# Causal and class attention on eight cores: the order of scores, values and maximum matmuls in TensorE's class steps

## The chip, the cores and the metric

The kernel runs on the 8 NeuronCores of one Trainium2 chip. Each core takes half of one sequence's query tiles; no data goes between cores during the launch. The metric is the device time of the slowest core, in microseconds (us), as the median of several executions.

## The reference

Two attentions are computed on the layer-normed input and added to it. The input is x of shape (4, 2048, 256), with 16 heads of 16 channels.

```
xn  = layernorm(x)
out = x + attn(xn) + ffn(xn)

attn: q, k = split(xn @ W_attn.T); v = xn                    # causal
      att = softmax(where(tril, q k^T / 4, -inf))
      y = (beta*att + alpha*softmax(1e4*I) - gamma*softmax(1e4*tril)) @ v

ffn:  q, k, v = xn @ W_qkv
      sim = mean over heads of cos(q_token, guide), scaled to 0..1
      pos = sim > 0.9
      each token attends to the 5 register tokens and the tokens of its own class (pos / not pos);
      the 5 register tokens take the mean of both classes' results
      out = result @ W_proj + b_proj
```

The first is called the causal attention below, the second the class attention.

## The kernel before, in words

The work of a core is staged as follows. `prepare` reads and norms the input, and begins the similarity. `attend` then projects queries and keys (the "jobs"), splits them into three bf16 parts that are stored and loaded again as operands, and runs the attention: first four groups of four heads of the causal attention, then four groups of the class attention. A group has two blocks of 512 queries (units i = 0 and 1); a class group has between them a unit for the register tokens (REG_UNIT) that is one step long.

A unit goes over its keys in tiles of 128, one tile a step. For step s the engines do this:

- TensorE makes four scores (line 1095, one head each: 128 keys by 512 queries) in a ring of three PSUM banks. ScalarE turns each into exponentials in `prob` (line 1207).
- Two steps later (LAG = 2) TensorE multiplies the four heads' exponentials by the values and adds them up in `o_ps` (line 1123). This is the event "pv", called the values here. For the register unit it is cut in four quarters (line 1117).
- The exponentials need each query's maximum score, which has to be known before the unit starts. So the maxima of later units are made ahead, in items (line 1048): two matmuls, for two heads at 64 rows of the array each, write 2 x 512 scores into a slot; VectorE reduces the slot to maxima (line 1277). There are two slots, of two PSUM banks each, used in turn.
- The slots also serve other small work, each called a slot user here: `reg_item` (line 1065, the maxima of the register queries, four column blocks), `reg_turn` (line 1071), `turn_max` (line 1058, a unit's packed maxima transposed, to be loaded as operand rows by SyncE's queue), and `turn_o` (lines 1170 and 1167, a finished output block transposed). Behind the last item of a unit VectorE packs its maxima (lines 1262 to 1266), which the `turn_max` one step later waits for.

The order of all this is not chosen by a scheduler at run time. `attend_plan` writes one list of events, and each engine walks through it in that order and issues its own part. A slot user has the number k; for it TensorE waits until VectorE has read the slot user k - 2:

```python
                if kind in kind_slots and event[1] >= 2:
                    pe.wait_ge(slot_used, event[1] - 1)
```

In a causal step the items are placed by a running estimate of the engines' times (`Pace`). In a class step they are placed by the number of the score: `share` items belong to the step, two in nearly all until the items are used up. Half of them stand behind score 0 and half behind score 2. Behind the last score come the values of two steps ago, then the other slot users of the step (`reg_item`, `reg_turn`, `turn_o`, `turn_max`). In a step without items the values stand already behind the third score. In the step behind the register unit's, the register unit's four quarters stand behind the four scores.

Of the kernel before, what the change touches and what calls it, by code (L numbers as in the profile page):

```python
# [31 lines left out]
HG = 4  # L32
GPB = H // HG
# [14 lines left out]
LAG = 2  # L48
PRING = 4
BUFS = 3  # L50
CAUSAL, CLASS = 0, 1
REG_UNIT = -1
# [630 lines left out]
def attend_plan():  # L683

    units, steps, last_step, first_step = [], [], {}, {}
    for n in range(2 * GPB):
        for i in (0, 1) if n // GPB == CAUSAL else (0, REG_UNIT, 1):
            u = len(units)
            units.append((n, i))
            first_step[u] = len(steps)
            count = 1 if i == REG_UNIT else (8 * (i + 1) if n // GPB == CAUSAL else TILES)
            steps += [(u, j) for j in range(count)]
            last_step[len(steps) - 1] = u  # L700
    stream, seen = [], set()
    for u, (n, i) in enumerate(units):
        if i == REG_UNIT:
            continue
        items = []
        for a in range(HG // 2):
            for t in range(4):
                keys = 2 * P * (4 * i + t + 1) if n // GPB == CAUSAL else T
                for kb in range(-(-keys // QB)):
                    w = min(QB, keys - kb * QB)  # L710
                    items.append((u, a, t, kb, w, n // GPB == CAUSAL and kb * QB + w == keys))
        for x, item in enumerate(items):
            stream.append(item + (x == len(items) - 1, n not in seen))
            seen.add(n)
    weight = np.cumsum([0] + [2 * item[4] for item in stream])

    def step_weight(s):
        u, j = steps[s]
        n, i = units[u]
        return 0 if i == REG_UNIT else HG * (QB - low(n, i, j))  # L720

    done_at = np.cumsum([0] + [step_weight(s) for s in range(len(steps))])
    end_of = {}
    for x, item in enumerate(stream):
        if item[6]:
            end_of[item[0]] = x + 1
    events, k, at, turns = [], 0, 0, []
    pace = Pace()

    def put_item():  # L730
        nonlocal k, at
        events.append(("item", k) + stream[at])
        columns, last = 2 * stream[at][4], stream[at][6]
        pace.slot(k, columns / 2400, columns / 960 + 0.07 + 0.8 * last)
        k, at = k + 1, at + 1
        return stream[at - 1][0] if stream[at - 1][6] else None

    def take_turns():
        nonlocal k, turns
        for u in turns:  # L740
            events.append(("turn_max", k, u))
            pace.slot(k, 0.06, 0.2)
            k += 1
        turns = []


    after = {SPLITS[FIRST - 1]: ["load"], ("x", 11, 1): ["dots2"], VALUE_JOBS[0]: ["norms2"], ("x", 15, 1): ["dots3"],
             VALUE_JOBS[1]: ["norms3"], VALUE_JOBS[2]: ["terms", "reuse"], ("mean",): ["edges"],
             SPLITS[FIRST + 2]: ["ends"], SPLITS[FIRST + 3]: ["classes"], SPLITS[FIRST + 4]: ["key_classes"],
             SPLITS[FIRST + 5]: ["query_classes"]}  # L750
    credit = 0.0
    for job in range(len(JOBS)):
        names = after.get(JOBS[job], ())
        events.append(("job", job))
        events += [(name,) for name in names]
        if job + 1 >= ITEMS_FROM:
            credit += JOB_COST - (SPLIT_COST if JOBS[job] in SPLIT_NUMBER else 0)
            credit -= sum(EVENT_COST.get(name, 0) for name in names)
        while credit > 0:
            credit -= ITEM_COST * stream[at][4] / QB  # L760
            u = put_item()
            take_turns()
            turns = [u] if u is not None else []
    take_turns()
    last_unit = len(units) - 1
    for pos in range(len(steps) + LAG + 2):
        packed, quarters, valued = [], [], False
        if 0 <= pos - LAG < len(steps) and units[steps[pos - LAG][0]][1] == REG_UNIT:
            quarters = [("pv", pos - LAG, x) for x in range(4)]
        if pos < len(steps):  # L770
            u, j = steps[pos]
            n, i = units[u]
            most = int(np.searchsorted(weight, min(done_at[pos + 1] + AHEAD, weight[-1])))
            least = max([0] + [x for later, x in end_of.items() if first_step[later] - 4 <= pos])
            share = max(0, max(most, least) - at)
            width = QB if i == REG_UNIT else QB - low(n, i, j)
            for h in range(1 if i == REG_UNIT else HG):
                events.append(("exp", pos, h))
                pace.exp(width)
                if quarters:  # L780
                    events.append(quarters.pop(0))
                elif h == 2 and not share and pos >= LAG:
                    events.append(("pv", pos - LAG, 3))
                    valued = True
                if n // GPB == CAUSAL:

                    if at < most and pace.read[k % 2] <= pace.tensor:
                        packed.append(put_item())
                elif h % 2 == 0:
                    for _ in range(share if i == REG_UNIT else share - share // 2 if h == 0 else share // 2):  # L790
                        packed.append(put_item())
            while at < least:
                packed.append(put_item())
        if 0 <= pos - LAG < len(steps):
            if not valued:
                events += quarters if units[steps[pos - LAG][0]][1] == REG_UNIT else [("pv", pos - LAG, 3)]
                v, jv = steps[pos - LAG]
                pace.values(QB if units[v][1] == REG_UNIT else QB - low(*units[v], jv))
        if pos < len(steps):
            if n // GPB == CLASS and i == 0 and 1 <= j <= KBLOCKS:  # L800
                events.append(("reg_item", k, n, j - 1))
                pace.slot(k, 0.28, 0.6)
                k += 1
            if n // GPB == CLASS and i == 0 and j == KBLOCKS + 2:
                events.append(("reg_turn", k, n))
                k += 1
        if pos - LAG - 1 in last_step:
            events.append(("turn_o", k, last_step[pos - LAG - 1]))
            pace.slot(k, 0.43, 0.7)
            k += 1  # L810
        take_turns()
        turns = [u for u in packed if u is not None]

        for x, t in enumerate(FIN_ORDER[0:4]):
            for kind, j in (("fin_turn", 6 + 2 * x), ("fin_out", 7 + 2 * x)):
                if pos == first_step[last_unit] + j:
                    events.append((kind, k, t))
                    k += 1
    pending = []
    for t in FIN_ORDER[4:8]:  # L820
        pending.append(("fin_out", t))
        events.append(("fin_turn", k, t))
        k += 1
        if len(pending) > 1:
            events.append((pending[0][0], k, pending.pop(0)[1]))
            k += 1
    events.append((pending[0][0], k, pending[0][1]))
    assert at == len(stream) and not turns
    return units, steps, first_step, last_step, events


def low(n, i, j):

    return P * (j // 2 - 4 * i) if n // GPB == CAUSAL and j >= 8 * i else 0


def attend(nc, sems, ins, ops, parts, masks, spl, similar, sim, nonreg, xn_t, prob, v_a, v_f, base, y_f, y_reg, out,
# [3 lines left out]


    units, steps, first_step, last_step, events = attend_plan()
    MAIN = [u for u, (_, i) in enumerate(units) if i != REG_UNIT]
    ROWS_DMA = 16 * 2 * HG
# [675 lines left out]
```

## Time and profile before

| | |
|---|---|
| time, median of 3 runs | 856.72 us (856.31 to 858.37) |
| span of the profiled execution, slowest core | 852.8 us |
| spans of the 8 cores | 848.2 to 852.8 us |
| TensorE, matmuls in flight | 792.7 us (93%) |
| VectorE busy | 597.2 us (70%) |
| ScalarE busy | 518.6 us (61%) |
| GpSimd busy | 61.3 us (7%) |
| granted TensorE clock, mean of the span | 0.974 |

The span is the time from the first to the last instruction of a core in one profiled execution. The device time has some work before and after it, so the profiled execution's own time lies near the median above, 3.9 us over the span. Matmuls are pipelined: a matmul's record covers its flight, and overlaps the next one's. The cost of a matmul is therefore read from the start of one to the start of the next, not from its length. The causal attention's steps run until 465.3 us of the span, the class attention's from there on; items are made until 782.8 us.

### The profile page before, as it was taken

To read this page: it belongs to the slowest core of one execution; us is meant where nothing else is said; L and a number is where in the kernel's file an instruction comes from. 1 tells how busy PE (TensorE), PEld (TensorE's weight loads), DVE (VectorE), ACT (ScalarE), POOL (GpSimd) and SP (SyncE) were. 2 spreads that over 40 slices of the span, in tenths; PEclk is the share of its full clock that TensorE was granted. 3 is DMA by queue.
4 is the path that set the end of the run, shared out by engine and by line. 5 is a ranking of instruction groups with operands and counts; after the bars stand their busy time and mean duration, and the time that the engine had idled before them with its cause. 6 is when DMAs were issued, how large, how long until landed. Compare 5 with 4: busy or idle time off the path is not lost.

```text
span 852.8 us, 13261 instructions; the slowest of 8 cores (848.2 to 852.8 us)
## 1 busy us (share of the span) xinstructions
PE 792.7 (93%) x5246; PEld 254.3 (30%) x5246; DVE 597.2 (70%) x751; ACT 518.6 (61%) x1023; POOL 61.3 (7%) x60
## 2 busy tenths in 40 slices
PE   5998789958799999999999999999999999999997
PEld 2363233522232332332322223222322223222333
DVE  3973066836668688788787987899788987897012
ACT  1243211313377777677787776777677776777883
POOL 0642000014300000000000000000000000000000
PEclk9999989987889999999999999999999999999999
DMA  7825800837570240510601500070000000000001
GB/s 203 286 100 112 148 1 1 135 81 168 130 134 1 48 66 1 87 32 1 118 1 23 96 1 2 2 116 2 2 1 2 1 2 2 1 1 1 3 16 35
DMA packets 26774, 46.09 MB, mean 54 GB/s; under 512 B 6392, under 2 KB 17152, under 8 KB 26392
## 3 DMA queue, kind: packets, MB, share of 16 engines
q1 hardware_dynamic: 26712, 45.25, 25.3%
q8 instruction: 41, 0.67, 0.4%
q14 instruction: 21, 0.17, 0.1%
HBM read 32.23 MB, written 10.51 MB: 50 GB/s over the span
## 4 chain that ended last, share of the span: by engine, by line
PE 69%; DVE 9%; ACT 6%; issue 3%; DMA 3%; SPq 1%; POOL 1%; ACTq 0%; DVEq 0%; POOLq 0%
PE att_score L1095 22%; PE att_o_ps L1123 21%; PE att_slot L1048 13%; DVE att_part_max L1277 6%; ACT prob L1207 4%; PE att_score L598 3%; PE att_score L581 2%; DMA ops_qt<-q_parts 1%; PE att_slot L1052 1%; PE att_slot L1170 1%; PE att_score L575 1%; PE att_slot L1160 1%; PE att_score L1099 1%; PE att_score L1086 1%; DMA q_parts<-prob 1%
## 5 line engine op out<-in xcount | busy, mean ns | idle before, releaser
L1277 DVE TENSOR_REDUCE att_part_max<-att_slot 128x2 f32<-128x1024 f32 (+1 forms) x416 | 474.8, 1180 | 122.0 <-PE att_slot L1048 76.5
L1207 ACT ACTIVATE prob<-att_score 128x512 f32<-128x512 f32 (+3 forms) x900 | 448.3, 554 | 150.2 <-PE att_score L1095 114.0
L1095 PE MATMUL att_score<-ops_qt,ops_kt 124*128 124x512 bf16 (+3 forms) x896 | 285.4, 365 | 4.8 <-ACT prob L1207 4.0
L1048 PE MATMUL att_slot<-ops_kt,ops_qt 58*128 58x512 bf16 (+1 forms) x832 | 159.5, 381 | 15.5 <-DVE att_part_max L1277 8.4
L1095 PEld LDWEIGHTS att_score<-ops_qt,ops_kt 124*128 124x128 bf16 x896 | 73.4, 97 | 238.1 <-ACT prob L1207 170.6
L1123 PE MATMUL att_o_ps<-prob,v_f 128*17 128x512 f32 x1024 | 134.5, 598 | 0.0
L1048 PEld LDWEIGHTS att_slot<-ops_kt,ops_qt 58*128 58x128 bf16 x832 | 39.7, 93 | 144.8 <-issue 76.5
L1123 PE MATMUL att_o_ps<-prob,v_a 128*17 128x512 f32 (+3 forms) x768 | 80.6, 491 | 0.0
L598 PE MATMUL att_score<-prob,w_f 128*128 128x512 f32 x48 | 30.6, 772 | 10.0 <-ACTq L625 10.0
L323 PE MATMUL cls_bank<-ops_kt,w_p 128*128 128x512 f32 x64 | 32.3, 660 | 7.9 <-DMA ops_kt<-in_x_t 6.9
L619 DVE TENSOR_TENSOR prob<-att_score,prob 128x512 f32<-128x512 f32 x24 | 16.6, 691 | 29.2 <-ACT prob L611 23.9
L626 ACT CAST prob<-prob 128x512 bf16<-128x512 f32 x24 | 14.8, 618 | 33.7 <-DVE prob L619 33.7
L611 ACT CAST prob<-att_score 128x512 bf16<-128x512 f32 x24 | 14.0, 584 | 34.0 <-PE att_score L598 27.0
L581 PE MATMUL att_score<-ops_kt,w_p 128*128 128x512 f32 x64 | 31.3, 632 | 2.6 <-ACTq L625 2.6
L633 POOL TENSOR_TENSOR prob<-prob 128x512 bf16<-128x512 f32 x24 | 28.0, 1166 | 69.7 <-ACT prob L626 62.3
L1190 ACT ACTIVATE ops_qt<-att_score 128x512 f32<-128x512 f32 x16 | 9.6, 597 | 33.4 <-PE att_score L581 33.4
L1387 DVE RECIPROCAL att_inv<-att_slot 128x16 f32<-128x16 f32 (+1 forms) x20 | 4.8, 240 | 33.1 <-PE att_slot L1170 31.6
L1099 PE MATMUL att_score<-mask_exp,ident_bf 128*128 128x128 bf16 x128 | 26.4, 224 | 0.0
L1123 PEld LDWEIGHTS att_o_ps<-prob,v_f 128*17 128x17 f32 x1024 | 17.0, 95 | 30.0 <-ACT prob L1207 23.7
L598 PE MATMUL att_score<-prob,w_a 128*128 128x512 f32 x48 | 22.3, 607 | 1.2 <-PEq L219 1.2
L604 ACT COPY v_f<-att_score 128x512 f32<-128x512 f32 x8 | 4.7, 587 | 29.3 <-PE att_score L575 29.3
L323 PEld LDWEIGHTS cls_bank<-ops_kt,w_p 128*128 128x128 f32 x64 | 13.0, 210 | 27.0 <-issue 16.8
(153 smaller groups left out, 419.9 us busy)
## 6 DMA issues: line engine op xcount, KB each, us to landing
ops_kt<-in_x_t SPq DMA_DIRECT2D x16, 512.0 KB, 7.9
k_parts<-prob SPq DMA_DIRECT2D x32, 192.0 KB, 3.3
ops_kt<-k_parts SPq DMA_DIRECT2D x16, 384.0 KB
ops_kt<-k_parts SPq DMA_DIRECT2D x16, 256.0 KB
q_parts<-prob SPq DMA_DIRECT2D x16, 192.0 KB, 3.1
ops_qt<-q_parts SPq DMA_DIRECT2D x16, 192.0 KB
prob<-in_x_own SPq DMA_DIRECT2D x1, 2048.0 KB, 16.5
ops_kt<-k_parts SPq DMA_DIRECT2D x16, 128.0 KB
```

Of the source, the lines that this page charges most:

```text
L323: mm = nc.tensor.matmul(out[:, :], w_c[:, k, m * P:(m + 1) * P], xb[blk][:, k, :], start=(k == 0), stop=(k == KC - 1))
L581: mm = nc.tensor.matmul(out, similar["w_c"][:, k, m * P:(m + 1) * P], similar["xb"][blk][:, k, :], start=(k == 0), stop=(k == KC - 1))
L598: mm = nc.tensor.matmul(out, w[:, k, at:at + P], tokens, start=(k == 0), stop=(k == KC - 1))
L619: nc.vector.tensor_tensor(spl["rest"][:, s % REST_RING, :], bank, spl["split"][:, s % SPLIT_RING, high, :], ALU.subtract).then_inc(spl["re ...
L626: nc.scalar.copy(spl["split"][:, s % SPLIT_RING, 1, :], spl["rest"][:, s % REST_RING, :])\
L633: nc.gpsimd.tensor_tensor(spl["split"][:, s % SPLIT_RING, low, :], spl["rest"][:, s % REST_RING, :], spl["split"][:, s % SPLIT_RING, 1, :] ...
L1048: mm = nc.tensor.matmul(slots[k % 2][:, par, 0:w], qt[n % BUFS][rows, h, q0:q0 + P], kt[n % BUFS][rows, h, kb * QB:kb * QB + w], start=Tru ...
L1095: mm = nc.tensor.matmul(score[:, e % SRING, lo:QB], kt[n % BUFS][0:ROWS, h, j * P:(j + 1) * P], qt[n % BUFS][0:ROWS, h, i * QB + lo:(i + 1 ...
L1099: mm = nc.tensor.matmul(score[:, e % SRING, lo:lo + P], const["ident_bf"][:, :], const["mask_exp"][:, :], start=False, stop=True)
L1123: mm = nc.tensor.matmul(o_ps[32 * h:32 * h + VW, lo:QB], v[:, j, h0 + h, :], prob[:, s % PRING, h, lo:QB], start=(j == 0), stop=(s in last ...
L1207: nc.scalar.activation(prob[:, s % PRING, h, lo:QB], score[:, e % SRING, lo:QB], ACT.Exp, scale=SCALE).then_inc(exp_done, 1)
L1277: nc.vector.tensor_reduce(maxima[:, :, a, t, kb:kb + 1], slots[k % 2][:, :, 0:w], AX.X, ALU.max)\
```

## The change

The change touches two conditions of `attend_plan`, and by them only the class attention's steps. The values of a class step now always stand behind its third score. Its items all stand behind its fourth score (in the register unit's step behind its only one, as before). Where the step has other slot users, those follow directly behind the items, since the values no longer stand between.

```diff
                 if quarters:
                     events.append(quarters.pop(0))
-                elif h == 2 and not share and pos >= LAG:
+                elif h == 2 and (not share or n // GPB == CLASS) and pos >= LAG:
                     events.append(("pv", pos - LAG, 3))
                     valued = True
                 if n // GPB == CAUSAL:

                     if at < most and pace.read[k % 2] <= pace.tensor:
                         packed.append(put_item())
-                elif h % 2 == 0:
-                    for _ in range(share if i == REG_UNIT else share - share // 2 if h == 0 else share // 2):
+                elif h == (0 if i == REG_UNIT else HG - 1):
+                    for _ in range(share):
                         packed.append(put_item())
```

TensorE's order in a class step with a `turn_max` behind it, before. (L1095 is a score, L1048 x2 one item's pair, L1123 the values, L1058 the `turn_max`.)

```order
L1095 MATMUL att_score<-ops_qt,ops_kt 128x512
L1048 MATMUL att_slot<-ops_kt,ops_qt 128x512 x2
L1095 MATMUL att_score<-ops_qt,ops_kt 128x512 x2
L1048 MATMUL att_slot<-ops_kt,ops_qt 128x512 x2
L1095 MATMUL att_score<-ops_qt,ops_kt 128x512
L1123 MATMUL att_o_ps<-prob,v_f 17x512 x4
L1058 MATMUL att_slot<-shapes,att_packed 32x128
L1095 MATMUL att_score<-ops_qt,ops_kt 128x512
```

The same step now:

```order
L1095 MATMUL att_score<-ops_qt,ops_kt 128x512 x3
L1123 MATMUL att_o_ps<-prob,v_f 17x512 x4
L1095 MATMUL att_score<-ops_qt,ops_kt 128x512
L1048 MATMUL att_slot<-ops_kt,ops_qt 128x512 x4
L1058 MATMUL att_slot<-shapes,att_packed 32x128
L1095 MATMUL att_score<-ops_qt,ops_kt 128x512 x3
```

The two items' pairs stand together (x4) behind the fourth score and directly before the `turn_max`; the values moved from behind the fourth score to before it. A step without `turn_max` has the same order less that row.

TensorE's order around a step with a `reg_item` (L1065) and a `turn_o` (L1170), before:

```order
L1095 MATMUL att_score<-ops_qt,ops_kt 128x512
L1048 MATMUL att_slot<-ops_kt,ops_qt 128x512 x2
L1095 MATMUL att_score<-ops_qt,ops_kt 128x512 x2
L1048 MATMUL att_slot<-ops_kt,ops_qt 128x512 x2
L1095 MATMUL att_score<-ops_qt,ops_kt 128x512
L1123 MATMUL att_o_ps<-prob,v_f 17x512 x4
L1065 MATMUL att_slot<-ops_kt,ops_qr 32x512 x4
L1170 MATMUL att_slot<-shapes,att_o_sb 128x128 x4
L1095 MATMUL att_score<-ops_qt,ops_kt 128x512
```

The same step now:

```order
L1095 MATMUL att_score<-ops_qt,ops_kt 128x512 x3
L1123 MATMUL att_o_ps<-prob,v_f 17x512 x4
L1095 MATMUL att_score<-ops_qt,ops_kt 128x512
L1048 MATMUL att_slot<-ops_kt,ops_qt 128x512 x4
L1065 MATMUL att_slot<-ops_kt,ops_qr 32x512 x4
L1170 MATMUL att_slot<-shapes,att_o_sb 128x128 x4
L1095 MATMUL att_score<-ops_qt,ops_kt 128x512 x3
```

Four slot users (two items, `reg_item`, `turn_o`) now follow one another without scores or values between them.

TensorE's order in a step with the register unit's quarters (L1117 x16 is one quarter), before:

```order
L1095 MATMUL att_score<-ops_qt,ops_kt 128x512
L1117 MATMUL att_o_ps<-prob,v_f 17x8 x16
L1048 MATMUL att_slot<-ops_kt,ops_qt 128x512 x2
L1095 MATMUL att_score<-ops_qt,ops_kt 128x512
L1117 MATMUL att_o_ps<-prob,v_f 17x8 x16
L1095 MATMUL att_score<-ops_qt,ops_kt 128x512
L1117 MATMUL att_o_ps<-prob,v_f 17x8 x16
L1048 MATMUL att_slot<-ops_kt,ops_qt 128x512 x2
L1095 MATMUL att_score<-ops_qt,ops_kt 128x512
L1117 MATMUL att_o_ps<-prob,v_f 17x8 x16
L1170 MATMUL att_slot<-shapes,att_o_sb 128x128 x4
L1095 MATMUL att_score<-ops_qt,ops_kt 128x512
```

The same step now:

```order
L1095 MATMUL att_score<-ops_qt,ops_kt 128x512
L1117 MATMUL att_o_ps<-prob,v_f 17x8 x16
L1095 MATMUL att_score<-ops_qt,ops_kt 128x512
L1117 MATMUL att_o_ps<-prob,v_f 17x8 x16
L1095 MATMUL att_score<-ops_qt,ops_kt 128x512
L1117 MATMUL att_o_ps<-prob,v_f 17x8 x16
L1095 MATMUL att_score<-ops_qt,ops_kt 128x512
L1117 MATMUL att_o_ps<-prob,v_f 17x8 x16
L1048 MATMUL att_slot<-ops_kt,ops_qt 128x512 x4
L1170 MATMUL att_slot<-shapes,att_o_sb 128x128 x4
L1095 MATMUL att_score<-ops_qt,ops_kt 128x512 x3
```

The items that stood between the quarters and the scores are behind the last quarter, directly before the `turn_o`.

## Rows read from the trace of the kernel before

**Rows 1.** The page, first line.
```profile
span 852.8 us, 13261 instructions; the slowest of 8 cores (848.2 to 852.8 us)
```

**Rows 2.** Busy time by engine over the class steps with pairs: PE, PEld, DVE, ACT, POOL, clock, DMA.
```profile
465.35:782.75 317.40, 314.86 (x2378) 80.02 (x2379) 271.91 (x298) 235.54 (x439) 0.72 (x1) 1.00 0.10 17
```

**Rows 3.** Timeline of TensorE, one plain step: start us, length us, engine, line, what, count.
```profile
560.77 0.39 PE L1095 MATMUL att_score<-ops_qt,ops_kt 124*128 124x512 bf16 x1
561.09 0.39 PE L1048 MATMUL att_slot<-ops_kt,ops_qt 58*128 58x512 bf16 x2
561.41 0.61 PE L1095 MATMUL att_score<-ops_qt,ops_kt 124*128 124x512 bf16 x2
561.95 0.39 PE L1048 MATMUL att_slot<-ops_kt,ops_qt 58*128 58x512 bf16 x2
562.27 0.39 PE L1095 MATMUL att_score<-ops_qt,ops_kt 124*128 124x512 bf16 x1
562.59 1.05 PE L1123 MATMUL att_o_ps<-prob,v_f 128*17 128x512 f32 x8
563.58 0.39 PE L1095 MATMUL att_score<-ops_qt,ops_kt 124*128 124x512 bf16 x1
```

**Rows 4.** Timeline, TensorE and VectorE, two pairs in a row in the projection stage.
```profile
143.92 0.60 PE L1048 MATMUL att_slot<-ops_kt,ops_qt 58*128 58x512 bf16 x4
...
144.35 1.23 DVE L1277 TENSOR_REDUCE att_part_max<-att_slot 128x2 f32<-128x1024 f32 x1 [2.32 <-PE att_slot L1048]
...
144.46 0.28 PE L1052 MATMUL att_slot<-mask_max,ident_bf 128*128 128x128 bf16 x2
```

**Rows 5.** Timeline, VectorE and ScalarE, the plain step of rows 3.
```profile
561.25 2.16 ACT L1207 ACTIVATE prob<-att_score 128x512 f32<-128x512 f32 x4 [0.65 <-PE att_score L1095]
...
561.52 2.36 DVE L1277 TENSOR_REDUCE att_part_max<-att_slot 128x2 f32<-128x1024 f32 x2 [0.45 <-PE att_slot L1048]
```

**Rows 6.** Timeline, TensorE and VectorE, three slot users in a row.
```profile
115.33 0.39 PE L1048 MATMUL att_slot<-ops_kt,ops_qt 58*128 58x512 bf16 x2
115.44 0.69 DVE L1277 TENSOR_REDUCE att_part_max<-att_slot 128x2 f32<-128x512 f32 x1 [4.45 <-PE att_slot L1052]
...
116.19 0.39 PE L1048 MATMUL att_slot<-ops_kt,ops_qt 58*128 58x512 bf16 x2 [0.46 <-DVE att_part_max L1277]
```

**Rows 7.** Timeline of TensorE, register items and the output's turn.
```profile
566.27 0.40 PE L1065 MATMUL att_slot<-ops_kt,ops_qr 128*32 128x512 bf16 x4
566.60 0.39 PE L1095 MATMUL att_score<-ops_qt,ops_kt 124*128 124x512 bf16 x1
...
569.77 0.66 PE L1170 MATMUL att_slot<-shapes,att_o_sb 128*128 128x128 f32 x4
570.26 0.38 PE L1095 MATMUL att_score<-ops_qt,ops_kt 124*128 124x512 bf16 x1
```

**Rows 8.** Timeline of VectorE, the pack of a unit's maxima between reductions.
```profile
492.25 2.36 DVE L1277 TENSOR_REDUCE att_part_max<-att_slot 128x2 f32<-128x1024 f32 x2 [0.45 <-PE att_slot L1048]
...
495.27 1.22 DVE L1277 TENSOR_REDUCE att_part_max<-att_slot 128x2 f32<-128x1024 f32 x1
```

**Rows 9.** Timeline of TensorE, the maxima's turn and the score behind it.
```profile
497.11 0.28 PE L1058 MATMUL att_slot<-shapes,att_packed 128*32 128x128 f32 x1
497.23 0.38 PE L1095 MATMUL att_score<-ops_qt,ops_kt 124*128 124x512 bf16 x1
```

**Rows 10.** Timeline of TensorE, first score, first quarter and end of a quarter step.
```profile
516.88 0.39 PE L1095 MATMUL att_score<-ops_qt,ops_kt 124*128 124x512 bf16 x1
517.75 0.38 PE L1117 MATMUL att_o_ps<-prob,v_f 128*17 128x8 f32 x32 [0.48 <-ACT att_o_sb L1215]
...
521.09 0.38 PE L1095 MATMUL att_score<-ops_qt,ops_kt 124*128 124x512 bf16 x1
```

**Rows 11.** Busy time by engine around a fall of the clock, columns as in rows 2.
```profile
198.70:205.50 6.80, 4.21 (x17) 1.36 (x15) 5.68 (x11) 3.02 (x5) 3.47 (x3) 1.00 0.48 121
205.50:209.00 3.50, 3.29 (x5) 1.20 (x5) 0.90 (x3) 0.00 (x0) 0.00 (x0) 0.51 0.89 264
```

## The prediction

> **What bounds the kernel now.** I read the page for the span [rows 1], then the busy times of the stretch that the change touches [rows 2]: the steps of the class attention in which maximum matmuls are still made, 465.35 to 782.75 us. There TensorE has a matmul in flight for 314.9 of 317.4 us, VectorE works 271.9, ScalarE 235.5, DMA has a share of 0.10, and the granted clock is 1.00, the 2.4 GHz level. So TensorE sets the pace. The timeline of one plain step [rows 3] shows what it spends: the next step's first score starts 2.81 us after this one's (560.77 to 563.58). The reader is to see that cost hangs on who follows whom. Two scores in a row and then a pair take 0.54 us (561.41 to 561.95), one score and a pair 0.32, so a score behind a score costs 0.22 and one behind which another kind follows 0.32: each change of kind costs some 0.1 us. A pair of maximum matmuls costs 0.32 before a score, the four value matmuls 0.99. Two pairs in a row, then a matmul of another kind, took 0.54 (143.92 to 144.46, [rows 4]): the first pair costs 0.22 when a pair follows.
>
> The second thing to see is the ring of two PSUM slots. Everything the code counts with k (item, reg_item, reg_turn, turn_max, turn_o) takes the next slot, and TensorE waits for VectorE to have read slot k-2. VectorE starts its reduction 0.43 us after the pair's start (561.09 to 561.52), and two reductions in a row take 2.36 us [rows 5]; one alone takes 1.23 (144.35, again 0.43 behind its pair, [rows 4]). Where three slot users stand in a row, the wait is in the trace [rows 6]: the pair at 115.33 is followed by the next only at 116.19, after 0.46 us of idle time put down to VectorE, whose reduction of slot k-2 ran from 115.44 for 0.69, to 116.13. In the steps of now this wait is absent, because the two pairs are 0.86 us apart and scores and values (0.32 + 0.99) stand between the second pair and whatever slot comes after: 2.4 us after the first pair.
>
> **The change part by part.** It adds and removes no instruction; it moves them on TensorE (and ScalarE's copy of o_ps ahead of the fourth exponential in the few steps that have it). Of the 132 class steps, 106 have two pairs: 74 plain, 12 with a register item (R) behind, 4 with register item and turn of the output (RT), 4 with reg_turn, 6 with turn_max, 3 with the one-column-block turn_o of the register unit, 3 with the quarters of the register unit's values and a turn_o. The other 26 are untouched in order.
>
> *Plain step.* New order: score, score (0.22 each), score (0.32), values (0.99), score (0.32), pair (0.22), pair (0.32): 2.60 us by TensorE alone, two changes of kind fewer. Now the ring: call a the start of the first pair. VectorE reads both by a + 0.43 + 2.36 = a + 2.79; from the end of a reduction to the waiting matmul I take 0.06 us (116.13 to 116.19, [rows 6]). So the next step's second pair can't start before a + 2.85, and if it starts g behind its own first pair, with 2.38 us of TensorE from second pair to next first pair, the period is 2.38 + g and 2.38 + 2g = 2.85: g = 0.23, period 2.61. That is 0.20 less than 2.81; 74 x 0.20 = **-14.8 us**. Bounds: no wait, 0.21 a step (-15.5); the wait exposing the whole weight load too, some 0.1, 0.10 a step (-7.4). I take 0.20, since the 0.06 of [rows 6] holds for a matmul that waited, its weight load included.
>
> ScalarE doesn't take over: four exponentials take 2.16 us [rows 5]; the fourth score starts 1.74 us into the step, and its exponential is done by 1.74 + 0.43 + 0.60 = 2.8, while the third score of the next step (2.61 + 0.43) is the first that needs its bank.
>
> *Third slot user behind two pairs.* This is what the change puts in place of the cover. TensorE reaches it at a + 0.54, but slot k-2 is the first pair's: read at a + 0.43 + 1.23, so it starts at a + 1.72. That is 1.18 us in which TensorE is idle, and the scores of the next step are queued behind. Nothing on TensorE can pass it. From that slot's user to the next a are its own length and 2.06 us (0.22 + 0.22 + 0.32 + 0.99 + 0.32).
> - R: 1.72 + 0.33 (566.27 to 566.60) + 2.06 = 4.11, against 3.02 now (563.58 to 566.60, [rows 3, 7]): 12 x 1.09 = **+13.1**.
> - RT: the turn waits for the second pair's reduction, a + 2.85, then 0.49 and 2.06: 5.40, against 3.66 (566.60 to 570.26): 4 x 1.74 = **+7.0**.
> - reg_turn: 1.72 + 0.12 + 2.06 = 3.90 against 2.93, both with turn_max's length for its like [rows 9]: 4 x 0.97 = **+3.9**.
> - The register unit's turn_o, a single small transpose, by the same rows: 3 x 0.97 = **+2.9**.
> - turn_max: VectorE packs the maxima between the last reduction of a unit and the next; the next starts 0.66 us later (492.25 + 2.36 = 494.61 to 495.27, [rows 8]). So in the step behind, the first reduction starts at 2.79 + 0.66 - 2.61 = a + 0.84, not 0.43, ends at 2.06, and turn_max starts at 2.12: step 4.30 against 2.93: 6 x 1.37 = **+8.2**.
> - The quarter steps: four times score and quarter (0.32 + 0.31) = 2.52, then 1.72 + 0.49: 4.73. Now 4.21, of which 0.48 is a wait for the copy of o_ps [rows 10]; with two pairs and a score between the last values and the first quarter that wait goes. 3 x 0.52 = **+1.6**.
> - The last turn_max (step 205, whose pairs are in step 204) is reached 2.6 us after a, while the pack ends at 2.79 + 0.66 and it starts at 3.5: **+1.0**.
>
> Sum: -14.8 + 13.1 + 7.0 + 3.9 + 2.9 + 8.2 + 1.6 + 1.0 = **+22.9 us**. Beside the profiled span of 852.8 that is a span of 875.7; the median of the runs shown lies 3.9 above the span, so 856.7 + 22.9 = 879.6, given as **879.5 us**. SyncE's queue is not moved past anything of weight: the turn's row loads start up to 1.4 us later, and the unit that needs them begins seven steps on. The operands' loads are issued by the step's first score and are two groups ahead.
>
> The Trainium skill speaks for the change in "TensorEngine Tiling (Array Packing)", Tiling Modes: a change of tiling mode drains the array. The 0.1 us per change of kind in [rows 3] fits it; by that rule alone the sum would be the first rival's. Its "Perfetto Trace Analysis", Matmuls, speaks against: independent matmul groups should rotate through PSUM banks so that reading one overlaps the next; two slots can't do that for three users in a row, and by it the result is the forecast's.
>
> **Rivals.**
> 1. *Only the changes of kind count*: the third slot user does not wait because its slot was read in time. Then all 106 steps save 0.21 and the quarter steps 0.48 more: -23.7, 833 us. For it: TensorE is the bound in every row of the stretch. Against: it needs a reduction of 1.23 us to be over within 0.54 us of its matmul. The point from which it decides: a mean stall under 0.45 us in the 32 steps with a third user makes the change break even (14.8 / 32); I work out 1.2. Chance 0.05.
> 2. *The clock falls too.* In the four runs of R steps (3 x 4.11 + 5.40 = 17.7 us each) TensorE has nothing in flight for 4 x 1.1 + 0.7 = 5.1 us, so is busy 71%. In [rows 11], behind a stretch at the upper level with TensorE 62% busy (4.21 of 6.8 us), it fell to 1.2 GHz for 3.5 us; the 99% of [rows 2] holds the upper level, and 71% lies between. If it falls twice in each run, half of the 3.5 us is lost each time: 4 x 2 x 1.75 = +14, 893.6 us. The skill's "TensorE: Matmul & The Clock Gate", Part 1, has activity hold the clock up. Chance 0.08.
> 3. *The plain steps gain nothing*: the wait of the second pair feeds back, VectorE's 2.79 + 0.06 = 2.85 becomes the period, above 2.81. For it: the margin is 0.02 us. Against: the first pair isn't held by it. +37.7 + 3.0 = 897 us. Chance 0.03.
> 4. *Waits half as long as worked out*, through overlaps that I don't see: +37.7/2 - 14.8 = +4, 861 us. Chance 0.04. That the order isn't changed as said is excluded by the listing of the engine's instructions.
>
> **How the numbers follow.** The forecast has 0.80; its own range is 875 (waits 10% smaller, all of the 0.21 gained) to 887 (gain of 0.10). The range given, 869 to 890, reaches beyond it part of the way to the fourth and the second rival. About 0.3% (2.6 us) is what a measurement of this kernel can tell from no change. Faster: rival 1 and a little, 0.06; same 0.02; slower 0.92.
>
> **What would show it.** In the timeline after, a plain step of 2.61 us whose four maximum matmuls stand in one row; an idle time of about 1.1 us on TensorE in front of every register item (16), turn_max (6), reg_turn (4) and turn_o, put down to VectorE's maximum reduction; R steps of 4.1 us; the stretch 22 us longer; granted clock 1.00 in it; all before 465 us as it was. Wrong if those idle times are missing or under half a microsecond, if the plain step isn't near 2.6, or if the clock falls.

## The result, and the profile after

The changed kernel takes 883.4 and 881.4 us, against 856.6 us of the kernel before (856.3 to 858.4 over four runs): a ratio of 1.0297, 95% interval 1.0274 to 1.0321, which is 25.4 us more. Two further runs of the changed kernel, at 902 and 904 us, had one die at a lower clock and are left out, as are such runs from the ratios and such cores from the spans below. The forecast was 879.5.

The page's first lines, of the slowest core (core 1):

```profile
span 881.6 us, 13261 instructions; the slowest of 8 cores (868.4 to 881.6 us)
...
PE 783.4 (89%) x5246; PEld 254.0 (29%) x5246; DVE 596.9 (68%) x751; ACT 518.7 (59%) x1023; POOL 61.2 (7%) x60
```

The stretch of the changed steps, in the columns of [rows 2]. It was 317.40 us and is 342.95, 25.6 more; TensorE's time with matmuls in flight fell from 314.9 to 302.4, that of the others is the same to 3 us. So no engine got more to do: TensorE waits.

```profile
467.80:810.75 342.95, 302.40 (x2382) 79.44 (x2380) 269.75 (x297) 235.53 (x439) 0.72 (x1) 0.99 0.09 16
```

What TensorE waited for in that stretch (engine and line, for what; us in total, times, longest). Before, there was one such wait of 0.4 us for line 1277 here; now there are 36 ahead of slot users other than items, 40.2 us together:

```profile
PE att_slot L1065 <- DVE att_part_max L1277: 17.3, 16, 1.1
PE att_slot L1058 <- DVE att_part_max L1277: 9.0, 6, 1.5
PE att_slot L1170 <- DVE att_part_max L1277: 6.3, 7, 1.1
PE att_slot L1071 <- DVE att_part_max L1277: 4.3, 4, 1.1
PE att_slot L1167 <- DVE att_part_max L1277: 3.3, 3, 1.1
```

The timeline of a plain step, the counterpart of [rows 3] and [rows 5]: 497.91 to 500.54 is 2.63, and its neighbours are 2.59 and 2.60. The four maximum matmuls stand in one row. VectorE's two reductions begin 0.43 us behind the pair's start (499.97 to 500.40), after an idle time of VectorE of only 0.24 us.

```profile
497.91 0.82 PE L1095 MATMUL att_score<-ops_qt,ops_kt 124*128 124x512 bf16 x3
...
498.67 1.05 PE L1123 MATMUL att_o_ps<-prob,v_f 128*17 128x512 f32 x8
...
499.65 0.39 PE L1095 MATMUL att_score<-ops_qt,ops_kt 124*128 124x512 bf16 x1
...
499.97 0.64 PE L1048 MATMUL att_slot<-ops_kt,ops_qt 58*128 58x512 bf16 x4
...
500.40 2.36 DVE L1277 TENSOR_REDUCE att_part_max<-att_slot 128x2 f32<-128x1024 f32 x2 [0.24 <-PE att_slot L1048]
...
500.54 0.82 PE L1095 MATMUL att_score<-ops_qt,ops_kt 124*128 124x512 bf16 x3
```

A step with a reg_turn: the pairs start at 493.51, VectorE's first reduction at 493.94, and the third slot user only at 495.22, 1.71 us behind the first pair. One reduction takes 1.23 us ([rows 4]), so the first slot had been read at 495.17. All that follows on TensorE is pushed back.

```profile
493.51 0.64 PE L1048 MATMUL att_slot<-ops_kt,ops_qt 58*128 58x512 bf16 x4
...
493.94 2.36 DVE L1277 TENSOR_REDUCE att_part_max<-att_slot 128x2 f32<-128x1024 f32 x2 [0.24 <-PE att_slot L1048]
...
495.22 0.27 PE L1071 MATMUL att_slot<-shapes,att_reg_packed 128*2 128x128 f32 x1 [1.07 <-DVE att_part_max L1277]
...
495.33 0.81 PE L1095 MATMUL att_score<-ops_qt,ops_kt 124*128 124x512 bf16 x3
```

Steps with register item and turn_o, and with register item alone, to be read against [rows 7]. The register item starts 1.71 us behind the pairs in both, the turn of the output another 1.13 us later, behind the second reduction (478.54 - 475.70 = 2.84). The scores from 479.12 take 1.42 us to the values, the values 1.84 to the next score, where the same work takes 0.75 and 0.98 from 484.75 on: in the first of the two the clock is at half.

```profile
475.70 0.61 PE L1048 MATMUL att_slot<-ops_kt,ops_qt 58*128 58x512 bf16 x4
477.41 0.40 PE L1065 MATMUL att_slot<-ops_kt,ops_qr 128*32 128x512 bf16 x4 [1.11 <-DVE att_part_max L1277]
478.54 0.78 PE L1170 MATMUL att_slot<-shapes,att_o_sb 128*128 128x128 f32 x4 [0.73 <-DVE att_part_max L1277]
479.12 1.49 PE L1095 MATMUL att_score<-ops_qt,ops_kt 124*128 124x512 bf16 x3
480.54 1.91 PE L1123 MATMUL att_o_ps<-prob,v_f 128*17 128x512 f32 x8
482.38 0.39 PE L1095 MATMUL att_score<-ops_qt,ops_kt 124*128 124x512 bf16 x1
482.70 0.61 PE L1048 MATMUL att_slot<-ops_kt,ops_qt 58*128 58x512 bf16 x4
484.41 0.40 PE L1065 MATMUL att_slot<-ops_kt,ops_qr 128*32 128x512 bf16 x4 [1.11 <-DVE att_part_max L1277]
484.75 0.82 PE L1095 MATMUL att_score<-ops_qt,ops_kt 124*128 124x512 bf16 x3
485.50 1.05 PE L1123 MATMUL att_o_ps<-prob,v_f 128*17 128x512 f32 x8
486.48 0.39 PE L1095 MATMUL att_score<-ops_qt,ops_kt 124*128 124x512 bf16 x1
```

The granted clock around it, in the columns of [rows 2]: 1.00, then 3.5 us at the lower level (0.51), then 1.00 again. Ahead of the fall TensorE had matmuls in flight for 1.56 of 3.4 us.

```profile
475.50:478.90 3.40, 1.56 (x12) 0.57 (x12) 2.77 (x3) 0.80 (x2) 0.00 (x0) 1.00 1.12 138
478.90:482.40 3.50, 3.50 (x15) 0.64 (x13) 0.93 (x3) 1.57 (x3) 0.72 (x1) 0.51 0.99 165
482.40:486.50 4.10, 2.99 (x25) 0.65 (x21) 2.95 (x3) 1.87 (x4) 0.00 (x0) 1.00 0.46 81
```

Such falls come one to three times per core in the stretch, each in or just behind a step with register item and turn_o: 20 falls in the 32 runs of register-item steps (four runs on each of eight cores), never two in one run. In the kernel before there is none in this stretch (clock 1.00, [rows 2]). On the core with one fall the stretch is 339.6 us, on the five with three it is 342.9: 1.65 us each, so an estimated 338.0 without any. Of the 25.4 us, then, 20.6 are the new order in the stretch, up to 5 the clock, and 0.9 the last turn_max behind it (step 205 takes 3.25 us, 2.08 before, of which step 206 gives 0.32 back, 1.95 in place of 2.27). That is 1.1 us more than the times differ by, and the part ahead of the stretch isn't the same from core to core and run to run (here core 1 enters the stretch at 467.8 us, core 0 at 466.2).

### The profile page after: what moved, and what is told of

Read it like the earlier page. It is cut to its first block, busy times and chain, and to the rows that moved or that the text cites. A ratio compares the mean times of both kernels' runs of the same rounds, so it can differ in the third digit from the quotient of the medians.

```text
span 881.6 us, 13261 instructions; the slowest of 8 cores (868.4 to 881.6 us)
## 1 busy us (share of the span) xinstructions
PE 783.4 (89%) x5246; PEld 254.0 (29%) x5246; DVE 596.9 (68%) x751; ACT 518.7 (59%) x1023; POOL 61.2 (7%) x60
## 4 chain that ended last, share of the span: by engine, by line
PE 66%; DVE 10%; ACT 6%; issue 4%; DMA 3%; SPq 2%; POOL 1%; ACTq 0%; DVEq 0%; POOLq 0%
PE att_score L1095 22%; PE att_o_ps L1123 21%; PE att_slot L1048 11%; DVE att_part_max L1277 8%; ACT prob L1207 4%; PE att_score L598 2%; PE att_score L581 2%; DMA ops_qt<-q_parts 1%; PE att_slot L1170 1%; DMA q_parts<-prob 1%; PE att_slot L1052 1%; PE att_score L575 1%; PE att_slot L1160 1%; PE att_score L1086 1%; PE att_score L1099 1%
## 5 line engine op out<-in xcount | busy, mean ns | idle before, releaser
L1095 PE MATMUL att_score<-ops_qt,ops_kt 124*128 124x512 bf16 (+3 forms) x896 | 269.0, 366 | 4.8 <-ACT prob L1207 4.2
L1048 PE MATMUL att_slot<-ops_kt,ops_qt 58*128 58x512 bf16 (+1 forms) x832 | 142.2, 379 | 15.2 <-DVE att_part_max L1277 9.8
L1095 PEld LDWEIGHTS att_score<-ops_qt,ops_kt 124*128 124x128 bf16 x896 | 75.5, 98 | 247.3 <-ACT prob L1207 191.8
L1123 PE MATMUL att_o_ps<-prob,v_f 128*17 128x512 f32 x1024 | 136.8, 607 | 0.0
L1123 PE MATMUL att_o_ps<-prob,v_a 128*17 128x512 f32 (+3 forms) x768 | 80.6, 491 | 0.0
L1048 PEld LDWEIGHTS att_slot<-ops_kt,ops_qt 58*128 58x128 bf16 x832 | 36.7, 93 | 108.9 <-issue 63.4
L323 PE MATMUL cls_bank<-ops_kt,w_p 128*128 128x512 f32 x64 | 35.0, 706 | 8.6 <-DMA ops_kt<-in_x_t 7.7
L619 DVE TENSOR_TENSOR prob<-att_score,prob 128x512 f32<-128x512 f32 x24 | 16.6, 691 | 29.3 <-ACT prob L611 24.2
L626 ACT CAST prob<-prob 128x512 bf16<-128x512 f32 x24 | 14.8, 618 | 32.7 <-DVE prob L619 32.7
L1123 PEld LDWEIGHTS att_o_ps<-prob,v_f 128*17 128x17 f32 x1024 | 17.1, 95 | 51.3 <-issue 47.9
L1065 PE MATMUL att_slot<-ops_kt,ops_qr 128*32 128x512 bf16 x64 | 6.4, 390 | 17.3 <-DVE att_part_max L1277 17.3
```

Of the source, the lines that this page charges most:

```text
L323: mm = nc.tensor.matmul(out[:, :], w_c[:, k, m * P:(m + 1) * P], xb[blk][:, k, :], start=(k == 0), stop=(k == KC - 1))
L619: nc.vector.tensor_tensor(spl["rest"][:, s % REST_RING, :], bank, spl["split"][:, s % SPLIT_RING, high, :], ALU.subtract).then_inc(spl["re ...
L626: nc.scalar.copy(spl["split"][:, s % SPLIT_RING, 1, :], spl["rest"][:, s % REST_RING, :])\
L1048: mm = nc.tensor.matmul(slots[k % 2][:, par, 0:w], qt[n % BUFS][rows, h, q0:q0 + P], kt[n % BUFS][rows, h, kb * QB:kb * QB + w], start=Tru ...
L1095: mm = nc.tensor.matmul(score[:, e % SRING, lo:QB], kt[n % BUFS][0:ROWS, h, j * P:(j + 1) * P], qt[n % BUFS][0:ROWS, h, i * QB + lo:(i + 1 ...
L1123: mm = nc.tensor.matmul(o_ps[32 * h:32 * h + VW, lo:QB], v[:, j, h0 + h, :], prob[:, s % PRING, h, lo:QB], start=(j == 0), stop=(s in last ...
```

## The experiments

Two theories stood against each other at the start. The **ring theory** is the prediction's: each slot user waits for the reduction of the one two before, and whatever follows two adjacent pairs is uncovered. Its rival says that the loss lies in the place of the pairs, or is a property of each step that does not depend on its neighbours. A third question was whether the clock falls because of TensorE's idle time. Beside the ratios the length of the stretch (first score of step 96, the first class step, to first score of step 205) is given, read from the cores' traces. It is 317.4 us on all eight cores of the kernel before.

**Other slot users ahead of the pairs.** The order of the change is kept, but register items, reg_turn, turn_o and turn_max are issued behind the values:

```diff
                 if quarters:
                     events.append(quarters.pop(0))
...
                     valued = True
+                if early and h == 2:
+                    others()
...
-        take_turns()
-        turns = [u for u in packed if u is not None]
+        if early:
+            turns, held = held, [u for u in packed if u is not None]
+        else:
+            turns, held = held + [u for u in packed if u is not None], []
```

(`early` is true in a class step of a main unit; `others()` issues what stood at the end of the step; through `held`, turn_max comes one step later.)

> The order of the change is kept (three scores, values, fourth score, both pairs), but the other slot users (register items, reg_turn, turn_o, turn_max) stand directly behind the values, ahead of the fourth score, and turn_max one step later than now. Ring theory (a third slot user behind two pairs waits for the first pair's reduction, which is the whole loss): no wait of 1.1 us is left; 74 plain steps and the 13 with reg_turn, turn_max or the small turn_o save 0.20 each, register-item steps cost 3.1 (VectorE bound) against 3.02, the quarter steps save 0.65: -18 us, 838 us, faster than both kernels, ratio 0.979. Rival (the loss lies in the position of the pairs behind the fourth score, whatever follows them): it stays near the changed kernel, 875 to 882 us, ratio 1.02 to 1.03.

Ratio 0.988, interval 0.975 to 1.001; the cores' spans are 834 to 842 us against some 850 before. The stretch is 304.8 us on all eight cores, 12.6 less than before and 38 less than the changed kernel. The register item now follows the values without a wait:

```profile
467.55 1.05 PE L1137 MATMUL att_o_ps<-prob,v_f 128*17 128x512 f32 x8
...
468.42 0.40 PE L1079 MATMUL att_slot<-ops_kt,ops_qr 128*32 128x512 bf16 x4
...
468.75 0.39 PE L1109 MATMUL att_score<-ops_qt,ops_kt 124*128 124x512 bf16 x1
...
469.07 0.93 PE L1062 MATMUL att_slot<-ops_kt,ops_qt 58*128 58x512 bf16 x4
```

The ring theory holds, and the rival does not: the pairs stand where they stood in the changed kernel, and the loss is gone. The size was missed by 5 us. The timeline of the steps behind a unit's last item tells most of it. VectorE, busy for 2.36 us of a 2.6 us step, gets the pack (0.65 us) as well; its reductions are late for the next step, and the pair behind turn_max waits 0.46 us. I had counted these six as plain steps of 2.6; with turn_max they take 3.23, 3.7 us together. The four steps behind a group's last register item take 2.90, another 1.2. Here VectorE is the bound.

```profile
488.78 0.22 DVE L1276 TENSOR_REDUCE att_minus_max<-att_part_max 128x16 f32<-128x64 f32 x1
...
489.41 2.35 DVE L1291 TENSOR_REDUCE att_part_max<-att_slot 128x2 f32<-128x1024 f32 x2
...
490.86 0.28 PE L1072 MATMUL att_slot<-shapes,att_packed 128*32 128x128 f32 x1
...
491.82 0.61 PE L1062 MATMUL att_slot<-ops_kt,ops_qt 58*128 58x512 bf16 x4 [0.46 <-DVE att_part_max L1291]
```

The same kernel once more, for the ratio:

> The same kernel as e7_others_early, timed once more, since its interval crossed 1 while the stretch of the changed steps was 12.6 us shorter than before on every core. If that stretch decides: ratio 0.985 (844 us), interval wholly below 1. If something outside of it takes the gain back: ratio 0.995 to 1.005.

Ratio 0.983, interval 0.972 to 0.994; 841.9 and 843.0 us; stretch 304.8 on every core. It is faster than both kernels.

**The new order in the 32 steps alone.** Against the changed kernel (`behind` is true where another slot user follows the step's pairs; the last lines bring back the old places of the items for all other steps):

```diff
+            behind = (bool(turns) or pos - LAG - 1 in last_step
+                      or (i == 0 and (1 <= j <= KBLOCKS or j == KBLOCKS + 2)))
+            late = n // GPB == CLASS and behind
...
-                elif h == 2 and (not share or n // GPB == CLASS) and pos >= LAG:
+                elif h == 2 and (not share or late) and pos >= LAG:
...
-                elif h == (0 if i == REG_UNIT else HG - 1):
-                    for _ in range(share):
+                elif late and i != REG_UNIT:
+                    for _ in range(share if h == HG - 1 else 0):
+                        packed.append(put_item())
+                elif h % 2 == 0:
+                    for _ in range(share if i == REG_UNIT else share - share // 2 if h == 0 else share // 2):
```

> The new order only in the 32 steps that have another slot user behind their pairs; the 74 plain steps keep the old order. Ring theory: the 32 steps lose 36.7 us as worked out, and each plain step of the old order behind one of them finds its first pair, 0.32 us behind the first score, as a further slot user: 0.5 to 0.7 us more in 17 places, 11 us; 904 us without falls of the clock, 909 with three of them, ratio 1.055 to 1.061. Additive rival (each step costs the same whatever its neighbour's order): 856.6 + 36.7 + 4.5 = 898, ratio 1.048. If the loss of the change were spread over all steps, it would be below the 882 of the changed kernel.

Ratio 1.070, interval 1.058 to 1.081. The cores' spans have a median of 908 us against 850 before: 58 us more, where the changed kernel has 25. What TensorE waited for in the stretch shows both parts (here line 1071 is the register item, 1054 an item's pair): the register items as in the change, and 17 waits of a plain step's own first pair, the number worked out.

```profile
PE att_slot L1071 <- DVE att_part_max L1283: 17.7, 16, 1.1
PE att_slot L1054 <- DVE att_part_max L1283: 9.9, 17, 0.6
```

Both numbers were too low, my 909 by some 5 us and the additive rival's 898 by 16, and both had reckoned with three falls of the clock where it fell 7 to 10 times per core. The stretch is 373.2 us with seven falls and 377.7 with ten, 1.5 us each, so some 363 without any: 45 us over the kernel before, against the 47.7 of the ring theory (36.7 + 11) and the 36.7 of the rival. The 17 waits of 9.9 us, which the rival does not have, decide between them.

**The new order in the plain steps alone** (`late = n // GPB == CLASS and not behind`, the rest as above).

> The new order only in the 74 plain steps; the 32 steps with another slot user keep the old order. Ring theory: the plain steps save 15.5 us, but where one of the 32 follows a plain step (17 places), its first pair stands 0.32 us behind the two pairs of the plain step, so it is a third slot user and waits until a + 1.72, and its second pair until a + 2.85: 1.1 us each, 0.6 in the quarter steps, 17.5 us together, with 1.6 for the packs and 1.2 at the last turn_max: 4.8 us more than before, 861 us, ratio 1.006, plus up to 3 us for falls of the clock. Additive rival (what a step costs does not hang on its neighbour's order): 856.6 - 15.5 = 842 us, ratio 0.983.

Ratio 1.000, interval 0.996 to 1.005. The stretch is 319.8 us, 2.4 more than before, and steps 205 and 206 cost 0.9 more. All the savings of the plain steps (15.5 us) are there and all are given back, with 2.4 more, where one of the 32 follows: reg_turn steps are 4.04 in place of 2.92 (worked out 4.05), turn_max steps 4.31. Additive would have been 302 us for the stretch. In all that is 3.3 us against the 4.8 worked out: I had charged 0.6 us to each quarter step, and they stay at 4.21, as the wait for the ring (0.48 us) now stands where the wait for the copy of o_ps stood. The clock did not fall in the stretch on any core. The third slot user is here the next step's own pair:

```profile
493.47 0.61 PE L1054 MATMUL att_slot<-ops_kt,ops_qt 58*128 58x512 bf16 x4
...
494.01 0.39 PE L1101 MATMUL att_score<-ops_qt,ops_kt 124*128 124x512 bf16 x1
...
495.19 0.39 PE L1054 MATMUL att_slot<-ops_kt,ops_qt 58*128 58x512 bf16 x2 [0.79 <-DVE att_part_max L1283]
```

**A shorter reduction.** In the changed kernel:

```diff
-                    nc.vector.tensor_reduce(maxima[:, :, a, t, kb:kb + 1], slots[k % 2][:, :, 0:w], AX.X, ALU.max)\
+                    nc.vector.tensor_reduce(maxima[:, :, a, t, kb:kb + 1], slots[k % 2][:, :, 0:w // 2 if n // GPB == CLASS else w], AX.X, ALU.max)\
```

> The changed kernel, but in the class attention VectorE reduces only the first 256 of each 512 scores of a slot; left out is the other half of the class maxima. A reduction is then 0.69 us in place of 1.22. Ring theory: the third slot user starts at a + 1.18 in place of a + 1.72, behind the turn of two at 1.8 in place of 2.85, turn_max at 1.18 in place of 2.12: 12 x 0.54 + 4 x 1.05 + 10 x 0.54 + 6 x 0.94 + 1 = 22.7 us less than the changed kernel, 859 us, or 855 if the clock doesn't fall either; ratio 0.998 to 1.003. Idle time of TensorE before a register item 0.57 us. Rival (the wait is for something else than the reduction's length): 0 to 1 us less than the changed kernel, 881 us.

851.6 us in the one run that counts, so there is no interval. The stretch is 315.3 us on all eight cores, 27.6 less than the changed kernel with three falls and 22.7 less than its 338.0 without (21.7 had been worked out for the stretch, and 1 for step 205); the clock did not fall in it on any core. The register item starts 1.18 us behind the pairs, after 0.57 us idle, both as worked out. A wait that shrinks by just what the reduction does is a wait for the reduction.

```profile
471.20 0.61 PE L1048 MATMUL att_slot<-ops_kt,ops_qt 58*128 58x512 bf16 x4
...
472.38 0.40 PE L1065 MATMUL att_slot<-ops_kt,ops_qr 128*32 128x512 bf16 x4 [0.57 <-DVE att_part_max L1277]
```

**TensorE kept at work while it waits.** In the changed kernel, the second pair of each of the 32 steps is issued five times into the same slot (`filled` holds the slot numbers of these pairs; the lines that fill it are left out here):

```diff
-                    for par in range(2):
+                    for par in list(range(2)) * (5 if k in filled else 1):
```

> The changed kernel with the second pair of each of the 32 steps issued five times in place of once, into the same slot with the same values: 0.86 us more work for TensorE, in the time in which it waits for the third slot user (its idle time there falls from 1.11 to some 0.25 us), and done before VectorE comes to that slot. Clock theory (the three falls to 1.2 GHz per core in the changed kernel, 1.5 us lost in each, come from TensorE's idle time in the runs of register-item steps): no fall in the class steps before the items end, register-item steps all 4.10, 877.5 us, ratio 1.024 to 1.025. Rival (the falls have another cause, or the extra matmuls cost their own time): 882 us or, with 0.86 x 32, up to 909, ratio 1.030 to 1.06.

The ratio of 1.030 (1.019 to 1.042) can't tell the two apart on this chip. The clock's record and the stretch can. The clock fell in the stretch on two of eight cores, once each (20 falls on eight cores in the changed kernel), and on the other six the stretch is 339.4 to 339.7 us, of which 1.1 to 1.4 are one new idle time put down to "issue" in step 114, a quarter step: 338.3, against the 338.0 that the changed kernel would have without falls. But for that idle time, whose cause is not known, the extra matmuls, twelve in a row with the pair itself, cost nothing. The register item starts at 1.71 us as before:

```profile
472.69 1.47 PE L1052 MATMUL att_slot<-ops_kt,ops_qt 58*128 58x512 bf16 x12
474.40 0.40 PE L1069 MATMUL att_slot<-ops_kt,ops_qr 128*32 128x512 bf16 x4 [0.24 <-DVE att_part_max L1281]
```

In the runs of register-item steps, where all 20 falls of the changed kernel were, there is now none, and every register-item step but the very first (3.82) takes 4.09 to 4.11. The two falls that are left, which "no fall" did not expect, both stand in step 114, directly behind the new idle time; it lasts 1.24 and 1.46 us on these two cores and 0.87 to 1.20 on the others. On core 3:

```profile
526.58 0.27 PE L1121 MATMUL att_o_ps<-prob,v_f 128*17 128x8 f32 x12 [1.24 <-issue]
526.78 2.74 PE L1052 MATMUL att_slot<-ops_kt,ops_qt 58*128 58x512 bf16 x12
```

So the falls of the changed kernel come from TensorE's idle time in those steps.

**Only the values moved.** In the kernel before:

```diff
-                elif h == 2 and not share and pos >= LAG:
+                elif h == 2 and (not share or n // GPB == CLASS) and pos >= LAG:
```

> Only the values are moved (behind the third score), the two pairs stay behind scores 1 and 3: score, pair, two scores, values, pair, score. The fourth score and the next step's first stand together, so one change of kind is saved of the two: a plain step 2.71 us, 0.10 less. With another slot user behind the fourth score that saving goes (2.93 against 2.93, register-item steps 3.14 against 3.02); the quarter steps save their 0.48. The slot users are 1.6 us or more behind the second pair: no wait on the ring. 74 x 0.10 = 7.4, less 1.9, plus 1.4: 6.9 us less than before, 850 us, ratio 0.992. Rival (moving the values away from the end of the step is itself what uncovers the waits): slower than before, ratio 1.01 to 1.02.

Ratio 1.011, interval 1.007 to 1.014: slower, where I expected faster. A plain step is 2.71 us as worked out. But I had looked only at the slot user behind the second pair, not at the one after that. The second pair now starts 1.85 us behind the first (494.56 to 496.41), so its reduction ends late, and the next step's first pair, which needs it, is close behind as soon as another slot user or a longer VectorE task comes between:

```profile
494.56 0.39 PE L1048 MATMUL att_slot<-ops_kt,ops_qt 58*128 58x512 bf16 x2
...
496.41 0.39 PE L1048 MATMUL att_slot<-ops_kt,ops_qt 58*128 58x512 bf16 x2
...
497.30 0.28 PE L1058 MATMUL att_slot<-shapes,att_packed 128*32 128x128 f32 x1 [0.18 <-DVE att_part_max L1277]
...
498.43 0.39 PE L1048 MATMUL att_slot<-ops_kt,ops_qt 58*128 58x512 bf16 x2 [0.63 <-DVE att_part_max L1277]
```

TensorE waited for VectorE 35 times in the stretch, 16.6 us together (12.8 of it ahead of 25 pairs); the stretch is 9.1 us longer in place of 6.9 shorter, and these waits are as long as that difference of 16.0. The rival gave the right number for another mechanism: the wait isn't at the step's end.

**Only the items moved.** In the changed kernel, the values last again (the first condition as before the change):

> Only the items are moved (both pairs behind the fourth score), the values stay last: four scores, two pairs, values. The fourth score now waits for the first one's exponential (1.08 us behind the first score, as the four scores in a row without items show), so a plain step is 2.93, 0.12 more than before, although two changes of kind are saved. The values stand between the pairs and the other slot users, which start 1.53 us behind the first pair against the 1.72 that the ring asks for: a wait of 0.2, and 0.3 to 1.1 us more per such step than before. 8.9 + 5.0 + 4.3 + 6.0 = 24 us more than before, 881 us, ratio 1.028, as slow as the changed kernel but by ScalarE's wait; few falls of the clock. Rival (the pairs' place at the end alone is what costs in the changed kernel): idle times of 1.1 us before the register items here too, 905 us.

Ratio 1.033, interval 1.025 to 1.042; 884.6 to 894.7 us. The stretch is 347.9 to 348.1 us, 30.5 more than before, where I had worked out 24: the plain steps took 12.0 more and not 8.9, and the rest of the miss is spread over the other steps. The register-item steps are 3.51 and show no wait of 1.1 us, so the place of the pairs alone isn't what costs in the changed kernel. The plain step is 2.98, bound by ScalarE: the fourth score waits for the first one's exponential, 1.14 us behind the first score (I had said 1.08). TensorE had no matmul in flight for some 42 us of the stretch, as much as in the changed kernel (40), but in 103 waits of 0.3 us for the most part, and the clock did not fall in the stretch on any core.

```profile
489.96 0.82 PE L1095 MATMUL att_score<-ops_qt,ops_kt 124*128 124x512 bf16 x3
491.10 0.39 PE L1095 MATMUL att_score<-ops_qt,ops_kt 124*128 124x512 bf16 x1 [0.32 <-ACT prob L1207]
...
491.42 0.61 PE L1048 MATMUL att_slot<-ops_kt,ops_qt 58*128 58x512 bf16 x4
...
491.96 1.05 PE L1123 MATMUL att_o_ps<-prob,v_f 128*17 128x512 f32 x8
```

## Why the prediction was right, and the step that failed

Its steps, with the median of the steps of each kind on core 1 of the changed kernel:

| step | count | before | forecast | measured |
|---|---|---|---|---|
| plain | 74 | 2.81 | 2.61 | 2.60 |
| register item | 12 | 3.02 | 4.11 | 4.10 (three, at falls of the clock, 5.28 to 5.69) |
| register item and turn_o | 4 | 3.66 | 5.40 | 5.40 to 5.81 |
| reg_turn | 4 | 2.92 | 3.90 | 3.88 |
| turn_max | 6 | 2.93 | 4.30 | 4.31 |
| small turn_o | 3 | 2.91 | 3.88 | 3.87 |
| quarter step | 3 | 4.21 | 4.73 | 4.73 |
| step 205 | 1 | 2.08 | 3.08 | 3.25 (0.32 given back by the next) |

The price of a change of kind was right (two fewer save 0.2 us a step; the Trainium skill's rule in "TensorEngine Tiling (Array Packing)", Tiling Modes, that a change of mode drains the array, agrees with it, and by itself would have made the kernel faster, as it did not), and so was the rule for the second pair: plain steps alternate between 2.59 and 2.63, mean 2.61. The wait of the third slot user was right to 0.01 us, and the short reduction and the move of the other slot users show that it is this wait. The sum without the clock was 21.9 us for the stretch (22.9 less step 205) and measured 20.6; of the missing 1.3 us 0.7 are the plain steps, which saved 15.5 and not 14.8, and 0.5 the first step with register item and turn_o, which had taken 4.15 before and not 3.66.

The step that failed is the clock, which I had put at nothing in the sum and taken as a rival of its own with 0.08. The prediction expected a granted clock of 1.00 in the stretch and named a fall as a sign of being wrong, and that sign came: the clock falls one to three times per core, 1.65 us each, up to 5 us in all. As a rival it was priced too high, at eight falls of 1.75. The place was named (the runs of register-item steps, TensorE busy 71%); it fell in 20 of the 32 such runs, and no row of before could tell in which. That the forecast of 879.5 lies only 3 us under the measured time is in part luck: the order alone cost 21.5 us where 22.9 were forecast, and that excess hides part of what the clock took. What the Trainium skill has in "TensorE: Matmul & The Clock Gate", Part 1, that activity holds the clock up, agrees with these falls and with their absence from those runs when the waits were filled.

The other rivals fell: the first (only changes of kind count) by the 36 waits of 40.2 us, the third (plain steps gain nothing) by 2.60 us, the fourth by waits of full length.

## What to carry to other kernels

A ring of n buffers needs cover for n + 1 users in a row (here two slots, and the third user in a row waited), so before grouping instructions of one kind list every user of the ring in issue order, across the ends of steps too, and check the distance from each to the one n before against the reader's full time. With the plain steps alone changed, 15.5 us were gained in one kind of step and 17.9 lost in the neighbours' slot users; with the values alone moved, 0.10 us a plain step was gained and more than that lost in the same way. A count by kinds of step does not see this. When an engine's order is changed for fewer switches, move the rare work with it: with the small slot users ahead of the pairs the same order is 1.7% faster instead of 3% slower.

## What was not expected of the hardware

- In the runs of register-item steps, with waits of 1.1 us in every 4 us step and one of 0.7 more at the turn_o, TensorE's clock came down to 1.2 GHz in 20 of 32 runs, for some 3.5 us at a time, in a stretch that is otherwise at 2.4 GHz. With the waits filled by repeated matmuls it fell in none of them. The clocks of the eight cores fall at different steps of the same program.
- A similar sum of idle time in shorter waits (42 us, most of them 0.3 us, with the items alone moved) brought no fall on any core.
- Six maximum pairs in a row (twelve matmuls) take 1.47 us of flight and cost nothing where they lie within the wait.
